# Edge counts and column offsets from ten-column products, chunk homes from TensorE, edge positions from one maximum

**Profile.** The page is one execution under the profiler, slowest core; times in us unless marked ns, Lnnn a source line. Parts: engine busy times, 40 slices in busy tenths (PEclk is TensorE's granted clock), DMA queues, the critical chain, the costliest instruction groups (busy, mean ns, idle before and its releaser), DMA issues. The chain is left out here.

```text
span 2590.8 us, 61471 instructions
## 1 busy us (share of the span) xinstructions
PE 2381.4 (92%) x15228; PEld 2046.8 (79%) x15229; DVE 1980.5 (76%) x6333; ACT 1717.7 (66%) x5993; POOL 1366.5 (53%) x1343
## 2 busy tenths in 40 slices
PE   4399999699999999999999999999999989729997
PEld 4288888478888888888888888888888878628886
DVE  7899998477777777777777777777777767856553
ACT  2777777477777777777777777777777745723432
POOL 2068888465555555555555555555555311567566
PEclk8699999899999999999999999999999999859998
DMA  7111111333333333333333333333335562346675
GB/s 158 48 33 36 33 32 36 104 109 102 106 100 103 103 100 106 101 102 104 99 106 101 101 104 99 106 100 102 105 117 117 72 189 82 137 174 209 208 120 64
DMA packets 154006, 267.36 MB, mean 103 GB/s; under 512 B 35152, under 2 KB 103342, under 8 KB 151779
## 3 DMA queue, kind: packets, MB, share of 16 engines
q0 software_dynamic: 64656, 147.39, 21.6%
q1 hardware_dynamic: 89245, 118.71, 17.0%
HBM read 215.87 MB, written 75.13 MB: 112 GB/s over the span
## 5 line engine op out<-in xcount | busy, mean ns | idle before, releaser
L1102 POOL DMA_INDIRECT work<-dst_half,stage_i x848 | 812.2, 958 | 756.5 <-PE ps L1310 582.2
L1293 PE MATMUL ps<-W2c,work 128*128 128x256 f32 x3392 | 803.7, 380 | 0.0
L1293 PEld LDWEIGHTS ps<-W2c,work 128*128 128x128 f32 x3392 | 612.8, 190 | 71.0
L1128 DVE TENSOR_TENSOR agg<-agg,ps 125x256 f32 x848 | 354.2, 418 | 254.9 <-PE ps L1310 247.2
L1234 ACT ACTIVATE work<-ps 128x512 f32<-128x512 f32 x424 | 251.9, 594 | 352.1 <-PE ps L1310 352.0
L1310 PE MATMUL ps<-work 128*125 128x256 f32 x1696 | 435.2, 379 | 1.3 <-ACT work L1255 1.3
L1249 ACT ACTIVATE work<-work 128x256 f32<-128x256 f32 x848 | 341.3, 404 | 54.3 <-DVE work L1155 50.4
L1207 DVE SCALAR_TENSOR_TENSOR work<-ps,work,b2c 128x256 f32<-128x256 f32 x848 | 368.4, 476 | 0.0
L1284 PE MATMUL ps<-ablk,work 128*128 x2544 | 351.0, 275 | 15.1 <-DVE work L1176 9.7
L543 POOL DMA_INDIRECT edge_records<-stage,work x208 | 274.3, 1319 | 141.0 <-PE ps L977 80.1
L1241 ACT ACTIVATE work<-work 128x256 f32<-128x256 f32 x848 | 340.8, 406 | 0.3
(11 more groups left out here) (299 smaller groups left out, 3353.2 us busy)
## 6 DMA issues: line engine op xcount, KB each, us to landing
work<-tile_sources SPq DMA_DIRECT2D x106, 250.0 KB
work<-dst_half,stage_i POOLq DMA_INDIRECT x848, 2.8
first_choice_tokens<-pad_rows SPq DMA_DIRECT2D x100, 128.5 KB
work<-first_choice_tokens SPq DMA_DIRECT2D x28, 258.0 KB, 3.8
work<-second_choice_tokens SPq DMA_DIRECT2D x28, 258.0 KB, 3.2
work<-first_choice_tokens SPq DMA_DIRECT2D x28, 256.0 KB
second_choice_tokens<-pad_rows SPq DMA_DIRECT2D x100, 64.5 KB
update_node_half<-work SPq DMA_DIRECT2D x25, 250.0 KB, 2.2
```

The lines of the kernel that those rows point to most:

```text
L1102: pool.indirect_dma_start(bg[:, r, u, :], None, dstd, bass.IndirectOffsetOnAxis(ap=stage_i[:, c:c + 1], axis=0)).then_inc(gath[r], 16)
L1128: v.tensor_tensor(d, d, ps[0:NB, (7, 0)[a.mod(2)], u * D:(u + 1) * D], ALU.add).then_inc(agg_add, 1)
L1293: last = t_.matmul(ps[:, 5 + s, u * D:(u + 1) * D], sT[:, a.mod(RT), u, k], W2c[:, k], start=(k == 0), stop=(k == KC - 1))
```

**Starting point.**

| | before |
|---|---|
| median of 3 runs | 2594.64 us (2592.84 to 2596.77) |
| profiled execution, its own time | 2592.81 us |
| its span in the trace | 2590.8 us |
| TensorE busy | 2381.4 us, 92% |
| VectorE busy | 1980.5 us, 76% |
| ScalarE busy | 1717.7 us, 66% |
| GpSimd busy | 1366.5 us, 53% |
| granted TensorE clock, mean | 0.957 of full speed |

**Reference program.**

```python
h = _layernorm(x)                               # 6250 x 256
hi, hj = h[ei], h[ej]                           # ei = src, unsorted; ej = dst
msg = jax.nn.silu(jnp.concatenate((hi, hj, d2), -1) @ mW1 + mb1)
msg = jax.nn.silu(_layer_norm(msg, ln_g, ln_b) @ mW2 + mb2)
agg = jax.ops.segment_sum(msg, ei, num_segments=6250)
...                                             # node update, then the experts
```

**Patch.** The counting products take a bank of ten columns each (80 of 500 columns in place of 800 of 50) and leave one row per bank. Column offsets are built from these in a small table, 40 rows (held twice, 104 partitions) by 50 blocks for each half of the groups. Positions of a bank take two products (a row of the table, and the earlier rows of a column plus 8192 on the edge's own row) in place of seven; VectorE finds the position by one maximum over PSUM in place of a product and a sum. Chunk homes come out of a few small TensorE products over a transposed table in place of 13 passes over 816 elements. Further: the row statistics write their unused output to SBUF, no longer wait for the counts, and the first rows of `x` are loaded ahead of the zero fill, `dst` and the edge weights after the next ones; the message bias has a load and a semaphore of its own; the variance and its root are taken inside the first group of the sorting loop; the table of tile blocks is made after that loop.

```diff
-                for g in range(NG - 1):
+                def bank_totals(h):
+                    dve.wait_ge(column_sums, 2 * h + 1)
+                    counts = ps[r_, 5 + h, 0:SB * BK].rearrange("p (i b) -> p i b", b=BK)
+                    link(v.tensor_copy(pre[r_, 1], counts[:, 0]))
+                    for i in range(1, SB - 1):
+                        link(v.tensor_tensor(pre[r_, i + 1], pre[r_, i], counts[:, i], ALU.add))
+                    link(v.tensor_tensor(rowtot[r_], pre[r_, SB - 1], counts[:, SB - 1], ALU.add))
+                    dve.sem_inc(column_operands, 1)
+                def column_starts(h):
...
+                for g in range(HG):
                     block_one_hots(g)
+                v.scalar_tensor_tensor(out=trib, in0=ident[:, :], scalar=OWN, in1=tri, op0=ALU.mult, op1=ALU.add).then_inc(tri_ready, 1)
...
+                block_one_hots(HG)
+                dve.wait_ge(tables_set, 10)
+                bank_totals(0)
+                block_one_hots(HG + 1)
+                column_starts(0)
+                for g in range(HG + 2, NG - 1):
+                    block_one_hots(g)
...
-                for k in range(KQ):
-                    link(v.scalar_tensor_tensor(out=sel[k % 2], in0=lcp, scalar=float(P * k), in1=step_of,
-                                                op0=ALU.is_le, op1=ALU.mult))
-                    link(v.tensor_reduce(out=dsum[:, :, k], in_=sel[k % 2], axis=AX.X, op=ALU.add))
-                link(v.tensor_tensor(home, dsum, jj, ALU.add))
...
+                bank_totals(1)
                 def take(g, s):
-                    v.tensor_tensor(prod[e, s % 2], one_hot(g)[e, s * SB:(s + 1) * SB, :],
-                                    ps[e, s, 0:SB * BK].rearrange("p (c b) -> p c b", c=SB),
-                                    ALU.mult).then_inc(rank_taken, 1)
-                def add_up(g, s):
-                    dve.wait_ge(rank_taken, g * NS + s + 1)
-                    v.tensor_reduce(out=pos[e, s * SB:(s + 1) * SB], in_=prod[e, s % 2], axis=AX.X, op=ALU.add).then_inc(pos_ready, 1)
+                    dve.wait_ge(rank_ps, g * NS + s + 1)
+                    v.tensor_reduce(out=pos[e, s * SB:(s + 1) * SB], in_=ps[e, s, 0:SB * BK].rearrange("p (c b) -> p c b", c=SB),
+                                    axis=AX.X, op=ALU.max).then_inc(rank_taken, 1)
...
-                for h in range(2):
-                    act.wait_ge(tt_ps, NG // 2 * (h + 1))
-                    nc.scalar.activation(tt[0:NC, NG // 2 * h:NG // 2 * (h + 1), :],
...
-                act.wait_ge(tt_ready, 2)
                 act.wait_ge(x_in[0], 32)
                 mean(0)
...
                 def position_sums(g, s):
-                    for j in range(s * NS, s * NS + NS):
-                        t_.matmul(ps[:, s, (j - s * NS) * CB * BK:(j + 1 - s * NS) * CB * BK],
-                                  ahead[0:65, j:j + 1].to_broadcast([65, P]),
-                                  tt[0:65, g, :].unsqueeze(1).to_broadcast([65, CB, BK]), start=(j == s * NS), stop=False)
-                    cols = ps[:, s, 0:SB * BK].rearrange("p (c r b) -> p c r b", r=CB, b=BK)
-                    t_.matmul(cols[:, :, 1, :], onesh[e, :], ...
+                    h, j = g // HG, g % HG * NS + s
+                    t_.matmul(ps[:, s, 0:SB * BK], rowsel[0:LOW + HB, j:j + 1].to_broadcast([LOW + HB, P]),
+                              bases[h][0:LOW + HB], start=True, stop=False)
                     t_.matmul(ps[:, s, 0:SB * BK], trib[e, :],
                               one_hot(g)[e, s * SB:(s + 1) * SB, :].rearrange("p c b -> p (c b)"),
                               start=False, stop=True).then_inc(rank_ps, 1)
+                def counts(g):
+                    pe.wait_ge(oh_ready, g + 1)
+                    for s in range(NS):
+                        j = g % HG * NS + s
+                        last = t_.matmul(ps[0:LOW + HB, 5 + g // HG, 0:SB * BK], pick[e, HB - 1 - j:HB - 1 - j + LOW + HB],
+                                         one_hot(g)[e, s * SB:(s + 1) * SB, :].rearrange("p c b -> p (c b)"),
+                                         start=(j == 0), stop=(j == HB - 1))
```

More of the change, by code:

```diff
@@ L56 @@
 RND = 12582912.0
+OWN = 8192.0
+assert CQ * (GQ + 1) <= OWN
 assert BK * NB == N and EC * NB == E and NG * GC == EC and NS * SB == GC
@@ L68 @@
 BATCHES = (8, 8, 5, 4)
+HG = NG // 2
+HB = HG * NS
+LOW = 64
+assert HB <= P // 2 and LOW + HB <= P
 PACE = (2, 4, 4, BK)
@@ L205, in gnn_moe_kernel @@
         blk2 = cut(EC, "p (c t) -> p c t", dt=bf16, t=2)
-        def chunks(dt=f32):
-            return cut(NG * BX, "p (g b) -> p g b", dt=dt, g=NG)
-        nchi = chunks(i32)
-        at[0] = 0
[L212 to L219, removed]
+        ring_end = RI * SB * (P + 2 * LO)
+        jj = cut(NG * KQ, "p (g k) -> p g k", g=NG)
+        same, lower = cut(LOW + HB), cut(LOW + HB)
+        bid = cut(BX)
+        pre, cum, whole32 = (cut(SB * BK, "p (i b) -> p i b", i=SB) for _ in range(3))
+        rowtot, shift_by = cut(BK), cut(BK)
+        nchr, lcr = [cut(BX) for _ in range(2)], [cut(BX) for _ in range(2)]
+        nchri = cut(BX, dt=i32)
+        not_last, start32, ntile = cut(1), cut(1), cut(1)
+        ntilei = cut(1, dt=i32)
+        spares, before, delta, step_of, qf, rf = (cut(NG) for _ in range(6))
+        turned_n = cut(2 * NG, "p (f g) -> p f g", f=2)
+        lci, qti, rti = (cut(NG, dt=i32) for _ in range(3))
+        assert at[0] <= ring_end, at[0]
+        at[0] = 0
+        rows_ge = cut(NG * P, "p (g n) -> p g n", g=NG)
+        m1, m2 = (cut(NG * KQ, "p (g k) -> p g k", g=NG) for _ in range(2))
+        assert at[0] <= 6 * EC
         at[0] = 0
@@ L225, in gnn_moe_kernel @@
         lo1 = cut(2 * SB * LO // 2, "p (r c n) -> p r c n", dt=bf16, r=2, c=SB)
-        prod = cut(2 * GC // NS * BK, "p (r c b) -> p r c b", r=2, c=SB)
+        prods = cut(2 * GC // NS * BK)
         val = cut(EC * 2, "p (c f) -> p c f", f=2)
@@ L230, in gnn_moe_kernel @@
         trib = cut(P // 2, dt=bf16)
-        pick = cut(NC, dt=bf16)[:, 0:2 * NC - 1]
-        ahead = cut(NC + 1, dt=bf16)[:, 0:NC]
+        pick = cut((LOW + 2 * HB) // 2, dt=bf16)
+        rowsel = cut(HB // 2, dt=bf16)
         spare = cut(NG)
-        tot = cut(BK)
-        ntile = cut(BK)
-        ntilei = cut(BK, dt=i32)
         start = cut(BK)
@@ L263, in gnn_moe_kernel @@
         iota_h = cut(LO // 2, "p (n t) -> p n t", dt=bf16, t=2)
-        tt = cut(NG * BK // 2, "p (g b) -> p g b", dt=bf16, g=NG)
+        bases = [cut(SB * BK // 2, dt=bf16) for _ in range(2)]
         home = cut(NG * KQ, "p (g k) -> p g k", dt=i32, g=NG)
@@ L296, in gnn_moe_kernel, with sem_of_first @@
         edges_in = sem("edges_in")
-        x_in = [sem(f"x_in{t}") for t in range(BK // 10)]
+        first_stage = []
+        def sem_of_first(name):
+            first_stage.append(nc.alloc_semaphore(name=name))
+            return first_stage[-1]
+        x_in = [sem_of_first(f"x_in{t}") for t in range(BK // 10)]
+        bias_in = sem_of_first("bias_row_in")
         w_in = sem("w_in")
@@ L310, in gnn_moe_kernel @@
         oh_ready = sem("block_one_hots")
[L311 to L314, removed]
+        tables_set = sem_of_first("prologue_tables_set")
+        column_sums = sem_of_first("column_sums")
+        column_operands = sem_of_first("column_operands")
+        home_operands = sem_of_first("home_operands")
+        home_sums = sem_of_first("home_sums")
         blk_ready = sem("blk_ready")
@@ L394, in _, with rows_of_x @@
                 sp.dma_start(srci[e], src.rearrange("(p c) -> p c", p=NB)).then_inc(src_in, 16)
-                sp.dma_start(dsti[e], dst.rearrange("(p c) -> p c", p=NB)).then_inc(edges_in, 16)
-                sp.dma_start(dwt[e], edge_w.rearrange("(p c) o -> p (c o)", p=NB)).then_inc(edges_in, 16)
+                xv = x.rearrange("(t p) f -> p t f", p=NB)
+                def rows_of_x(t):
+                    for p in PARTS:
+                        sp.dma_start(agg[p, t:t + 10, :], xv[p, t:t + 10, :]).then_inc(x_in[t // 10], 16)
+                rows_of_x(0)
                 sp.wait_ge(zeros_set, 1)
@@ L403, in _ @@
                 sp.dma_start(padd[0:P, :], rec[:, :, :].rearrange("p g f -> p (g f)")[:, 0:XB]).then_inc(zeros_out, 16)
[L404 to L407, removed]
+                sp.dma_start(mb1b, mb1.partition_broadcast(P)).then_inc(bias_in, 16)
+                sp.dma_start(w1c[0:1], mW1[2 * D:2 * D + 1, :]).then_inc(bias_in, 16)
+                rows_of_x(10)
+                sp.dma_start(dsti[e], dst.rearrange("(p c) -> p c", p=NB)).then_inc(edges_in, 16)
+                sp.dma_start(dwt[e], edge_w.rearrange("(p c) o -> p (c o)", p=NB)).then_inc(edges_in, 16)
+                for t in range(20, BK, 10):
+                    rows_of_x(t)
                 for h in range(2):
@@ L452, in _ @@
                              mW2.rearrange("(k p) n -> p k n", p=P)).then_inc(w2_in, 16)
+                sp.wait_ge(blk_ready, 2)
```

(189 more changed lines are left out.)

47 lines of the change are left out of this document (6 added, 41 removed).

**Forecast.** ScalarE's statistics were to set the loop's start, TensorE and VectorE together filled the loop, with GpSimd's scatters the next floor. Gains of 32 us at the start and 31 us in the loop, about 60 us, gave 2536 us, between 2515 and 2562.

**Outcome.** Faster: a run takes 1.3% less time than it did.

The kernel after the change takes 2560.52 us (median of 4 runs, 2558.53 to 2562.70) beside 2593.74 us before (the three runs told above and a fourth, 2592.43): ratio 0.9874, 95% interval 0.9861 to 0.9886. The profiled execution after spans 2559.9 us, 30.9 us less than before.

The account below looks back on a forecast made before the run.

Parts of the forecast that it names:

- The start: Stretch ahead of the sorting loop: statistics end near 80 us, homes near 75, sort starts about 83 us instead of 115, 32 gained.
- The pace: Sorting loop: 3.8 us a bank instead of 4.19, 0.39 times 80 banks giving 31 us.
- VectorE loses a pass of 0.67 us: Each bank of the sorting loop: one 0.67 us VectorE pass goes, if the maximum out of PSUM costs what the sum did.
- GpSimd's scatters: Sorting loop's next floor: 13 scatters a group at 1.376 us are 17.9 us, 3.58 us a bank.
- The unchanged tail behind the loop: After the sorting loop: may keep a little of the loop's 31 us gain; no size given.
- The way to a slower time: Homes' some sixty steps over a microsecond each, maximum twice the sum's time: about 2602 us; slower by over 0.2% chance 0.04.

**Why the gain came out at little more than half the forecast.**

**The main cause of the 33 us is the start of the sorting loop, which moved from 113.7 to 82.1 us.** Two chains ran side by side there: VectorE's tables and ScalarE's 50 row statistics. With the statistics alone held back to where they began before, the changed kernel took 2583.5 us; with 27 us of wide VectorE passes alone put back, as long as those that made the chunk homes before, 2587.6 us, against 2560.5 us with neither. Either chain by itself sets the old start to within 8 us, so it was the cutting of both that paid. The time of 2560.5 us lies at the slow end of the forecast 2515 to 2562: of its two gains, 32 us at the start and 31 us in the loop, the first came, and of the second about a fifth.

The two chains before, where both ended within 3 us of each other:

```profile
98.29 0.38 DVE L643 TENSOR_TENSOR work<-work 128x208 int32<-128x208 f32 x1
...
101.26 0.19 ACT L809 ACTIVATION_READ_ACCUMULATOR ps<-agg,work 125x1 f32 x1
...
102.11 1.25 DVE L655 TENSOR_TENSOR work<-ablk,ps 125x500 f32<-125x500 bf16 x2
```

The chunk homes were ready at 98.7 us, the last statistic at 101.5 us, and from 102.1 us VectorE still had to take the positions of the first group. In the changed kernel the homes are ready at 73.3 us, 25.4 us earlier. The other 6.2 us of the earlier start lie behind the homes (8.8 us from there to the sort in place of 15.0): the first group's positions are now taken at 50 us, ahead of the homes. That order was not tried by itself.

Point by point:

- *The start: the prediction had the sort begin at 83 us in place of 115, 32 us gained.* Right in size: 82.1 us, 31.6 us gained. The homes were to be ready near 75 us; they were at 73.3 us. Which chain comes last was wrong. ScalarE was to end near 80 us and set the start; its statistics began at 12.7 us, not at 15 to 20, and ended at 68.2 us, and it then waited for VectorE. So the 83 is in part luck: the chain that it was worked out from ended 12 us early, and a wait that was not in the sum made up for it. The timeline of the changed kernel shows the hand-over:

```profile
68.00 0.19 ACT L873 ACTIVATION_READ_ACCUMULATOR work<-agg,work 125x1 f32 x1
68.20 1.28 ACT L920 ACT_TABLE_LOAD   x1
...
72.93 0.37 DVE L778 TENSOR_TENSOR work<-ps,work 128x208 int32<-128x208 f32 x1 [6.58 <-PE ps L1023]
73.45 0.43 DVE L711 TENSOR_TENSOR work<-work 125x520 bf16<-125x520 bf16 x1
...
79.19 0.19 DVE L786 TENSOR_SCALAR mv<-mv 125x50 f32<-125x50 f32 x1
...
79.41 0.25 ACT L920 ACTIVATE mv<-mv 125x50 f32<-125x50 f32 x1 [9.93 <-DVE mv L786]
79.57 2.38 ACT L905 ACTIVATE work<-work 125x52 f32<-125x52 bf16 x10
```

  VectorE's first sort operand starts at 73.45 us, but ScalarE's weights for it come at 79.57 us, behind a root whose input VectorE makes after the operands of two banks. Whether making that input first would start the sort sooner was not tried.

- *The pace: the prediction had a bank of ten columns take 3.8 us in place of 4.19, 31 us gained over 80 banks.* This step failed. Measured from the end of the first group to the end of the last, a bank went from 4.247 to 4.167 us, 0.08 us times 75 banks, 6.0 us; and 3.6 us of that was lost again in the first group, which ran longer (25.7 us against 22.1). (The 4.19 divides 260 us by 62 passes of one row whose neighbours count 60 and 61; the copies that end the groups give 4.247.) The mis-sized term is TensorE's: 28.9 us of loads and gaps over 60 banks were counted as 0.48 us saved in each. In this stream the loads ran under products and cost next to nothing, and the 500 columns of the five small products did not go: one product streams them now. All position sums together held TensorE 0.54 us a bank before, by the starts of its products, so 0.48 us could not come out of them while two products of 500 columns stay, at 0.21 us each. With five loads a bank put back and the columns unchanged, the kernel took 2558.6 us and the pace was 4.171 us. What had shrunk was the column stream, from 1,250 to 1,000 columns a bank, 0.11 us by the starts; with 250 columns a bank put back the pace was 4.237 us and the time 2567.2 us. 0.11 times 75 would be 8.3 us; 6.0 arrived. The trace of the changed kernel shows TensorE's sort products waiting 2.2 us for ScalarE's weights between 140 and 400 us, where that of the kernel before shows no such wait; this may be the rest.

  The Trainium skill, "TensorE: Matmul & The Clock Gate", section "Step-by-step: what each phase is for", says that weight loads are pulled ahead of products in flight when the row groups don't conflict or the load goes to the background weight buffer, so that the next tile's load runs while this tile's product does. The trace agrees that they overlap: five loads with products of 100 columns hold TensorE 0.22 us, one with 500 columns 0.21 us. Which of the two conditions held, no run here shows.

- *VectorE loses a pass of 0.67 us, and the maximum costs what the sum did.* Right (670 against 665 ns), and worth nothing in the loop alone: with only the maximum put into the old kernel the pace stayed at 4.244 us, while VectorE's busy time over 260 us fell from 253.2 to 219.7 us. Yet it was needed: with the columns cut but a second VectorE pass of the same length added, the pace was 4.275 us. TensorE at 4.24 us and VectorE at about the same were two floors at about one height, and with both lowered TensorE's next floor lies only 0.08 us below (it is busy 257.8 of 260 us).

- *GpSimd's scatters were to be the next floor, 3.58 us a bank.* Never reached at 4.167 us; they were shorter too, 1229 ns in place of 1376.

- *The unchanged tail behind the loop may keep a little.* It kept 3.1 us by the two profiled executions, 1.6 us of it ahead of the first gather of the message stage (which starts at 505.9 us before, 473.5 us after). In five variants of the changed kernel the same stretch took 2136.6 to 2140.6 us, against 2136.5 before and 2139.6 after, so part of it is scatter; the rest stays open.

- *The way to a slower time: a chain of some sixty short steps to the homes at over a microsecond each, and a maximum of twice the sum's time.* Neither happened: from VectorE's first bank total of the second half of the groups at 47.7 us to the homes at 73.3 us took 25.6 us, table products on TensorE, waits and positions of the first group included, and the maximum took 670 ns.

Why the first group ran 3.6 us longer was read from the traces, not tried. TensorE's products of the second and the third bank sorted, before:

```profile
118.46 3.30 PE L977 MATMUL ps<-work 125*128 125x104 f32 x20
...
124.89 2.37 PE L977 MATMUL ps<-work 125*128 125x104 f32 x20
```

and after:

```profile
88.26 4.57 PE L1067 MATMUL ps<-work 125*128 125x104 f32 x20 [1.19 <-ACT work L905]
...
96.91 2.37 PE L1067 MATMUL ps<-work 125*128 125x104 f32 x20
```

From the sort's first product to the third bank's took 11.2 us before and 14.8 us after, which is all of the 3.6 us. TensorE first waits 1.2 us for ScalarE's weights. Then it works longer at the lower level of its clock: the granted clock was 0.90 at 120 to 122 us before, some 6 us after the first product, and still 0.50 at 92 to 94 us after, 10 us after it. What holds it down there stays open.

**What to carry to other kernels.**

Count a TensorE stage by the distance between the starts of its products, not by busy rows of weight loads: merging products that stream the same columns saved 0.01 us of the 0.48 us that the rows seemed to offer. Where two engines are both 97% busy or more, as here, cutting one of them bought nothing, and cutting both only the way to the next floor, so size that floor before summing. In a prologue with two chains side by side the gain is how far the later of the two ends moves, whichever chain that is before and after.

**What the runs showed of the hardware beyond that.**

Five VectorE passes over 125 x 500 elements took nearly the same time, whatever they did and wherever they read: 667 ns for the product with PSUM, 665 ns for the sum in SBUF, 670 ns for the maximum out of PSUM, 674 ns for the same maximum out of SBUF, 673 ns for the copy from PSUM to SBUF. ScalarE's statistics passes were slower in the changed kernel, where their unused output goes to SBUF instead of PSUM: 492 against 459 ns and 417 against 388 ns; no run changed that alone. The 32 small f32 products of 13 columns that make the chunk homes, each with a load, held TensorE 7 us at a granted clock of 0.50, and VectorE waited 6.6 us for them: these small products were not free, though TensorE was idle ahead of them. GpSimd's scatter took 1376 ns on average before and 1229 ns after, but 1102 ns with a second VectorE pass put back, where VectorE was busiest (98%), so VectorE's busy time alone doesn't explain it; that stays open.
